# Reordering ScalarE's, VectorE's and TensorE's work in the first step of a fused edge, mixer and feed-forward kernel

## What was changed

In the first step ScalarE converts the last weight slice before it starts the edges of image 2, and it makes two of the three tiles of the second norm before the last high half of layer two, the third after the edges are folded. VectorE takes the tokens and statistics of image 1 before the step, forms the green part of the gray sum and the blue part earlier, and spreads the edge taps in other portions. TensorE transposes the second norm ahead of the early products of tile 1, as in the other steps. No instruction is added or removed.

```diff
--- before.py
+++ after.py
@@ -496,9 +496,9 @@
                     act_fn(norm[:, t], h0[:, t], ACT.Identity, scale=rs1[:, 1, t:t + 1],
                            bias=nmr[:, par, 1, t:t + 1]).then_inc(norm_ok.sem, 1)
 
-            def normalize2(n, par):
+            def normalize2(n, par, tiles=range(NT)):
                 wait(act, ln2, n, NT + 7)
-                for t in range(NT):
+                for t in tiles:
                     act_fn(norm2[:, t], h1[:, par, t], ACT.Identity, scale=rs2[:, t:t + 1],
                            bias=nmr2[:, t:t + 1]).then_inc(norm2_ok.sem, 1)
 
@@ -557,8 +557,8 @@
                 w1_convert(6, 7)
                 h0_high(0, 2)
                 h0_high(0, 3)
+                w1_convert(7, NH)
                 edge_first(2, 0, 0, edge_init.sem, edge[0])
-                w1_convert(7, NH)
                 normalize(1, 1)
                 edge_first(2, 0, 1, edge_init.sem, edge[1])
                 h1_high(0, 0)
@@ -572,10 +572,10 @@
                 act.wait_ge(pow_const, 2)
                 act_fn(w2[:], k2_raw[:], ACT.Identity, scale=2.0, bias=minus_one[:, 0:1]).then_inc(w_ready[2], 1)
                 h1_high(0, 2)
-                edge_fold(2, (0,))
+                normalize2(1, 1, (0, 1))
                 h1_high(0, 3)
-                edge_fold(2, (1,))
-                normalize2(1, 1)
+                edge_fold(2)
+                normalize2(1, 1, (2,))
                 text_low_half(0)
                 x2_high(1)
                 normalize(2, 0)
@@ -1004,34 +1004,31 @@
             def first_step():
 
                 h0_low(0, 0)
-                tokens_first(1, 1)
-                norm1_stats_first(1, 0)
-                h0_low(0, 1)
-                norm1_stats_first(1, 1)
-                h0_low(0, 2)
                 moments(1, ln1, st1, mom1)
                 norm1_variances(1)
-                h0_low(0, 3)
+                h0_low(0, 1)
+                gray_green(2, 0)
+                h0_low(0, 2)
                 norm1_bias(1, 1)
                 gray_blue(2, 0)
-                edges(2, 0, 0, 1)
+                h0_low(0, 3)
                 residual_bias(1, 1)
                 norm1_residual(1)
+                edges(2, 0, 0, 2)
                 h1_low(0, 0)
                 for f in range(NF):
                     mix_taps(1, f)
-                edges(2, 0, 1, 5)
+                edges(2, 0, 2, 5)
                 h1_low(0, 1)
-                edges(2, 0, 5, 6)
                 scan_states(1)
-                edges(2, 0, 6, 10)
+                edges(2, 0, 5, 9)
                 blend(1)
-                edges(2, 0, 10, 13)
+                edges(2, 0, 9, 12)
                 h1_low(0, 2)
                 mixed_variance(1, 1)
-                edges(2, 0, 13, 15)
+                edges(2, 0, 12, 13)
                 norm2_bias(1)
-                edges(2, 0, 15, 16)
+                edges(2, 0, 13, 16)
                 h1_low(0, 3)
                 tokens_done(2)
                 norm1_stats(2)
@@ -1180,8 +1177,10 @@
             V.tensor_tensor(s_all[:, 1:2], s_all[:, 0:1], rows_all[:, row_at["s"][0] + 2:row_at["s"][1]], ALU.mult).then_inc(s_set, 1)
             w0_part(1, 1)
             x2_low(0)
-            tokens_first(1, 0)
-            gray_green(2, 0)
+            for j in range(2):
+                tokens_first(1, j)
+            for t in range(2):
+                norm1_stats_first(1, t)
             first_step()
             with dve.Fori(1, B - 3, 2) as b0:
                 for k in range(2):
@@ -1435,11 +1434,8 @@
                     layer3_text(b, early)
                     wait(pe, r1l_ok, b, NPAIR)
                     layer3_text(b, late)
-                    if not first:
-                        transposes(norm2, norm2_ok, n, pe_t2)
+                    transposes(norm2, norm2_ok, n, pe_t2)
                     layer3(b, (1,), early)
-                    if first:
-                        transposes(norm2, norm2_ok, n, pe_t2)
                     layer3(b, range(2), late)
                     text_to_tokens(b)
                 else:
```

## What the kernel has to compute

```python
def reference(x, txt, ...):
    h = tok(x)                         # gray = sum over channels; two 3x3 Scharr filters; (|e0|+|e1|)/2
    h = jnp.concatenate([h, txt], axis=1)            # (8, 333, 256)
    h = h + attn(_layernorm(h), ...)   # norm, 3-tap mixing over tokens, gates, scan over tokens, Wout
    h = h + ffn(_layernorm(h), k0, k1, k2, s0, s1, s2)
    return h

# ffn: kernels of +1/-1
    h = jnp.concatenate([x, -x], axis=-1)
    h = s0 * _conn_dense(k0, h);  h = jax.nn.relu(h) * 2     # 512 -> 1024
    h = s1 * _conn_dense(k1, h);  h = jax.nn.relu(h) * 2     # 1024 -> 1024
    h = s2 * _conn_dense(k2, h)                              # 1024 -> 256
```

## Baseline

| | |
|---|---|
| median of 3 runs | 340.54 us (340.48 to 341.16) |
| the profiled execution's own time | 340.74 us |
| its span | 338.9 us |
| TensorE (PE) busy | 332.6 us, 98% |
| VectorE (DVE) busy | 269.3 us, 79% |
| ScalarE (ACT) busy | 155.1 us, 46% |
| GpSimd (POOL) busy | 29.7 us, 9% |
| granted TensorE clock | 1.0 in the whole span |
| chain that ended last | PE 89%, DMA 3%, issue 3%, DVE 2%, ACT 1% |

### Profiler output for the unedited kernel

How to read it: one execution, slowest core, us unless ns; L and a number is a source line. 1 busy time by engine, 2 the same in 40 slices (tenths; PEclk the granted TensorE clock), 3 DMA queues, 4 the chain that set the end, 5 groups by cost and what they waited for, 6 DMA issues and landing times.

```text
span 338.9 us, 6023 instructions
## 1 busy us (share of the span) xinstructions
PE 332.6 (98%) x2222; PEld 238.1 (70%) x2222; DVE 269.3 (79%) x596; ACT 155.1 (46%) x272; POOL 29.7 (9%) x49
## 2 busy tenths in 40 slices
PE   8999989999999999999999999999999999999996
PEld 7767656786676866787666866777666875777665
DVE  5888869989997999889998899979998875625222
ACT  4578666258504663158513664057522645034110
POOL 5301100030001100101001100101001100000000
PEclk9999999999999999999999999999999999999999
DMA  7940032002400123001500023001200010001001
GB/s 208 328 124 0 1 96 71 2 1 68 139 2 0 42 64 102 2 0 41 164 0 0 34 68 102 0 0 43 71 2 0 2 40 2 1 0 42 2 0 40
DMA packets 15660, 16.14 MB, mean 48 GB/s; under 512 B 2375, under 2 KB 13859, under 8 KB 15639
## 3 DMA queue, kind: packets, MB, share of 16 engines
q1 hardware_dynamic: 15257, 15.52, 14.7%
q10 hardware_dynamic: 382, 0.34, 0.3%
HBM read 9.96 MB, written 2.73 MB: 37 GB/s over the span
## 4 chain that ended last, share of the span: by engine, by line
PE 89%; DMA 3%; issue 3%; DVE 2%; ACT 1%; SPq 1%; POOL 1%; POOLq 0%; DVEq 0%
PE psQ L1311 24%; PE psQ L1312 23%; PE psQ L1369 7%; PE psA L1236 5%; PE psB L1236 5%; PE psB L1304 5%; PE psA L1201 2%; PE psQ L1380 2%; PE psB L1243 2%; PE psQ L1320 2%; PE psA L1294 2%; DMA img<-in_x_dram 2%; PE psB L1247 1%; DMA seam<-gray 1%; PE psB L1312 1%
## 5 line engine op out<-in xcount | busy, mean ns | idle before, releaser
L1311 PE MATMUL psQ<-r0h,w 128*128 128x333 f16 x512 | 145.8, 304 | 1.4 <-ACT w L551 1.3
L1312 PE MATMUL psQ<-r0l,w 128*128 128x333 f16 x512 | 145.7, 304 | 0.0
L541 ACT ACTIVATE r<-psQ 128x666 f16<-128x666 f32 x32 | 23.2, 725 | 103.8 <-PE psQ L1312 103.8
L1311 PEld LDWEIGHTS psQ<-r0h,w 128*128 128x128 f16 x512 | 49.5, 97 | 27.9 <-issue 3.7
L741 DVE SCALAR_TENSOR_TENSOR edge<-gray,taps,edge 128x512 f32<-128x512 f32 x96 | 67.1, 746 | 1.0 <-ACT edge L476 0.8
L1312 PEld LDWEIGHTS psQ<-r0l,w 128*128 128x128 f16 x512 | 49.5, 97 | 23.1
L961 DVE SCALAR_TENSOR_TENSOR r<-psQ,r 128x666 f16<-128x666 f32 x32 | 27.3, 853 | 32.4 <-ACT r L541 32.4
L1369 PE MATMUL psQ<-w,r 128*128 128x256 f16 x224 | 26.9, 272 | 0.0
L443 POOL TENSOR_TENSOR rs<-var,neg_half 128x3 f32<-128x3 f32 x7 | 8.6, 1234 | 186.3 <-DVE var L935 186.3
L1369 PEld LDWEIGHTS psQ<-w,r 128*128 128x128 f16 x224 | 21.6, 98 | 2.9
L961 DVE SCALAR_TENSOR_TENSOR r0l<-psQ,r0h 128x666 f16<-128x666 f32 x24 | 19.8, 848 | 2.7 <-ACT r0h L541 2.7
(11 more groups left out here) (172 smaller groups left out, 493.2 us busy)
## 6 DMA issues: line engine op xcount, KB each, us to landing
img<-in_x_dram SPq DMA_DIRECT2D x7, 768.0 KB, 5.1
gray<-gray SPq DMA_DIRECT2D x12, 225.8 KB
out_dram<-outb SPq DMA_DIRECT2D x7, 256.0 KB
k_raw<-in_L_ffn_k_dram SPq DMA_DIRECT2D x1, 1024.0 KB, 6.3
w_in<-in_w_pack_dram SPq DMA_DIRECT2D x1, 704.0 KB, 7.8
h<-in_txt_dram SPq DMA_DIRECT2D x8, 77.0 KB
out_dram<-outb SPq DMA_DIRECT2D x7, 77.0 KB
img<-in_x_dram SPq DMA_DIRECT2D x4, 128.0 KB, 2.9
```

The source lines that it names most:

```text
L541: act_fn(dst[:, 2 * q:2 * q + 2, 0:S], src[:, :, 0:S], ACT.Relu).then_inc(done.sem, 1)
L1311: mm(dst, lhs, high[:, k, 0:S], start=first, stop=False)
L1312: return mm(dst, lhs, low[:, k, 0:S], start=False, stop=last)
```

## Forecast, written ahead of the run

TensorE, busy 98% of the span, was taken to bound the kernel. The terms -1.48 - 0.57 + 0.35 gave some -1.7 us, taken as -1.5 for a possible small wait elsewhere: 339.0 us, range 338.5 to 339.9.

## Timing with the edit

The edit saved 0.54% of the run time.

| | before | after |
|---|---|---|
| median of 5 runs | 340.54 us (340.41 to 341.39) | 338.73 us (338.45 to 339.14) |
| ratio | | 0.9946, 95% interval 0.9934 to 0.9957 |
| the profiled execution's span | 338.9 us | 337.4 us |

A forecast was written before the change was run, and what follows sets the result against it.

The forecast's parts named there:

- The bound: Whole kernel: TensorE, busy 98% of the span, bounds it, so reordering ScalarE and VectorE pays only where TensorE stands still.
- The wait for the slice: Layer two's last weight slice, step one: converted by about 41.7 us, it frees TensorE's next matmul from waiting; gain 1.48 us.
- The norm for the transposes: Behind the last weight slice, step one: the norm for TensorE's transposes should be there by about 43.8 us.
- The boundary: Step one to two: 0.57 us lost to late low halves and a late final sum on VectorE, all expected back.
- The new wait: Layer two's last low half, step one: wanted at about 71.0 us, ends near 71.3; about 0.35 us of new waiting.
- The way to the other side: Before the late text product: late norm scale, normalization delays last hidden pair, TensorE waits some 2.5 us; 341.5 us; slower 0.04.

## Review

### Why the prediction was right, and where its terms were not

The prediction was 339.0 us in a range of 338.5 to 339.9, from three terms: 1.48 us gained at the last weight slice, 0.57 at the boundary of steps one and two, 0.35 lost to a new wait. The kernel took 338.73 us for 340.54. The main cause is that TensorE no longer waits for the last weight slice: 1.49 us of the 1.86 that it gains in the traces. The sum of the terms was -1.7 us. Direction and places were right. One gain was 0.16 us too large, the loss 0.09 too large, and a gain of 0.22 was left out; that these offset each other, so that the sum is off by 0.16 us only, is in part luck. The forecast took -1.5 instead of -1.7, as a small wait might turn up elsewhere; none did, as the four stretches below account for the whole gain.

- **The bound.** That TensorE bounds the kernel, so that only its holes pay, was right. Its busy time is the same in both (332.6 and 332.7 us), and the whole gain is accounted for by four stretches of its timeline between 35 and 80 us: -1.49 us from step one's first matmul to the norm's transposes, -0.22 from there to the text product, +0.26 to step two's first matmul and -0.41 to its token transposes. Behind these each step takes the same in both kernels: 38.66 us from one step's token transposes to the next's before, 38.65 after. The Trainium skill (Perfetto Trace Analysis, Identifying the Most-Contended Engine) says that the matmul busy share isn't a good measure of the distance to the roofline. The trace agrees in one respect: the busy time of the kernel before holds six transposes that took 0.80 us up to the next start, of which 0.22 us was waiting.
- **The wait for the slice, 1.48 us.** Right: 1.49. Before, ScalarE's conversion of the last weight slice stood behind an edge start that waited for VectorE's gray sum (42.99 us), and TensorE waited for the slice until 44.93. But there were two ways around it, and the gains don't add. With only the slice moved ahead the kernel took 339.55 us, 1.0 us of gain, because the normalization still stood behind the late gray sum and the transposes waited 0.58 us. With the whole change but the slice left behind the edge start it took 339.14 us, and by the trace lost 0.15 us of the 1.86: a gray sum at 41.6 let the slice come in time. Slice and the transposes behind it together cost 1.70 us of waiting before; the slice's move alone takes back 1.12, the rest of the change without it 1.55, both 1.70. So the wait went for either of two reasons, and beside an early gray sum the slice's own place is worth only 0.15 us.
- **The norm for the transposes.** The prediction had its tiles ready at 43.8 after (they were, at 44.0, ahead of the 44.61 of their use), but took no gain from it. Before, the six transposes took 0.80 us, 0.22 more than the 0.58 that they need, since the last tile was still being made. This term was missing from the sum.
- **The boundary, 0.57 us.** The place was right, and all of the loss came back as forecast, but it was 0.41. The 3.98 us of the kernel before were taken from a start in the timeline to a start in the chain, and the chain has the same transposes 0.16 us later than the timeline (79.73 and 79.57). Within one view the kernel before needs 3.82 us and the changed one 3.41. Of the two reasons given, the transposes' place and VectorE's shorter queue, only the first counts by itself: with the transposes alone put back, the boundary took 3.82 us again and the kernel 339.20 us.
- **But the transposes' place needs the rest.** With their move alone made in the kernel before, the boundary fell to 3.41 us and the time didn't change (340.66 us for 340.57): TensorE waited 0.42 us for ScalarE's normalizations, which stood behind the last high half and an edge fold. In the changed kernel two of the three normalizations stand ahead of that half, and the variance in front of them is earlier (66.81 for 68.78 us). Which of these makes the move pay isn't shown, as neither was run without the other.
- **The new wait, 0.35 us.** The place was right, but the wait isn't new, and the size was 0.26. TensorE waited for the last low half of layer two before as well: the sixteen matmuls of the text product take 1.12 us where next to nothing waits, took 1.28 in step one before and 1.54 after, so that 0.16 us of waiting became 0.42. The prediction counted none before. In the changed kernel the wait is VectorE's: ScalarE's high half was done at 70.28, the three edge taps ran to 70.5, and the low half to 71.3. The taps start late because VectorE had idled 0.74 us for GpSimd's root. That other orders would save this wait wasn't tried.
- **The way to the other side**, normalization holding up the last high half until TensorE waits some 2.5 us, didn't come. The variance was there at 66.81, laid out for 66.9, and the high half started at 69.57, 0.93 us behind the start of the last matmul that it needs. In the same kernel an unhindered high half starts 0.34 us behind (61.85 for 61.51), so normalization held it up by about 0.6 us, and VectorE's taps ended later still.

### What to carry to other kernels

When a saturated engine waits for one instruction, look for what stands next behind the same late producer: taking the first out of the queue shows the second, so the wait is worth less by a part of it alone (here 1.12 of 1.70 us), and moving the producer itself may serve both (1.55). Price each hole from start to start within one view of the trace, at the pitch that the same instructions keep where nothing waits, never from one view's start to the other's. Measure a wait that you expect to be new in the kernel before too: here 0.16 of its 0.42 us had been there. A reordering can be worth nothing by itself and 0.4 us together with another, so test a bundle by taking one part out as well as by putting one part in.

### What the runs showed that had not been expected

- The idle time shown ahead of a matmul is less than what the wait costs, by what the modelled end of the matmul before overhangs. The matmuls start 0.142 us apart and are shown with 0.30 us, so the overhang is 0.16: the slice's wait was shown as 1.31 us and cost 1.48, the changed kernel's wait for the last low half was shown as 0.28 and cost 0.42. The same wait of 0.16 us before, and the transposes' waits of 0.22 and, with the slice moved alone, 0.58 us (spread over the six), have no idle entry of TensorE at all. One such wait is left in both kernels: in step one two matmuls start 0.44 us apart instead of 0.14 (40.47 and 40.91 before, 40.77 and 41.21 after), without an idle entry, so some 0.3 us may still be had there; no run tried it. The Trainium skill (TensorE: Matmul & The Clock Gate, Step-by-step: what each phase is for) says that one column enters the array in each cycle. By it 333 columns at 2.4 GHz take 139 ns, an estimate, and the trace's pitch of 142 ns at a granted clock of 1.0 agrees within about 3 ns. So the pitch, not the shown duration, is the matmul's cost here.
- The same prologue, with the same instructions, reached step one's first matmul between 34.48 and 35.12 us in the six profiled executions. That scatter of 0.6 us is larger than three of the four terms here, and stretches measured from a common start repeat to 0.01 us.
